# A graph attention layer: TensorE's loop over heads rotated, its bank-clearing products dropped

### What does this kernel compute?

```python
# x: 8192 x 256 f32, adj: 8192 x 8192 int32, W: 256 x 256, att: 4 x 128
h = jnp.maximum(_layernorm(x, axis=-1), 0.0)
h = (h @ W).reshape(n, 4, 64)                       # 4 heads of 64
e_src = jnp.einsum('nhd,hd->nh', h, att[:, :64])
e_dst = jnp.einsum('nhd,hd->nh', h, att[:, 64:])
scores = leaky_relu(e_src[:, None, :] + e_dst[None, :, :], 0.2)
scores = jnp.where((adj > 0)[:, :, None], scores, -jnp.inf)
alpha = softmax(scores, axis=1)
out = x + jnp.einsum('ijh,jhd->ihd', alpha, h).reshape(n, 256)
```

### What was edited?

TensorE's program for the main stage only. The first body of head 0 stands ahead of a single loop over 31 heads; in each pass of it the three other bodies of head `g` come first and then the first body of head `g + 1`. The three other bodies of the last head follow the loop. The loop over row blocks is gone. The clearing products are dropped, and the first real product into each bank carries `start=True`, so that it overwrites the bank; the tile of zeros and its memset go too, and the count that others wait for goes from 7 to 6.

```diff
-        zerob = sb("zerob", [P, GW], bf16)
...
-            pool.memset(zerob[:, :], 0.0).then_inc(const_rdy, 1)
...
-            def body(ib, prep):
-                def at_body(odd, g, tb, first):
-                    n = g * NB + tb
...
-                            if first and tt == 0:
-                                hold(pe, out_rdy, g * 6 + (bank + 1))
-                                pe.matmul(acc[:, bank, 0:1], zerob[:, 0:P], zerob[:, 0:1], start=True,
-                                          stop=False, skip_group_check=True)
...
-                                    ins = pe.matmul(group(m, i), rows, wts[:, 2 * k + b, m, 0:GW], start=False,
-                                                    stop=False, skip_group_check=True)
...
-                with pe.Fori(0, H) as h:
-                    g = ib * H + h
-                    at_body(0, g, 0, True)
-                    with pe.Fori(1, NB) as tb:
-                        at_body(0, g, tb, False)
-            blocks(pe, body)
+            def body(g, tb, first):
+                n = g * NB + tb
...
+                        if first and tt == 0:
+                            hold(pe, out_rdy, g * 6 + (bank + 1))
...
+                                ins = pe.matmul(group(m, i), rows, wts[:, 2 * k + b, m, 0:GW],
+                                                start=first and tt == 0 and b == 0 and i == rows_in(bank)[0],
+                                                stop=False, skip_group_check=True)
...
+            body(0, 0, True)
+            with pe.Fori(0, NI * H - 1) as g:
+                with pe.Fori(1, NB) as tb:
+                    body(g, tb, False)
+                body(g + 1, 0, True)
+            with pe.Fori(1, NB) as tb:
+                body(NI * H - 1, tb, False)
```

More of the change, by code:

```diff
@@ L632, in _ @@
             dve.wait_ge(h_rdy, NR + 2)
-            dve.wait_ge(const_rdy, 7)
+            dve.wait_ge(const_rdy, 6)
             with dve.Fori(0, H * NCH // NPB) as c4:
@@ L784, in _ @@
                 pe.sem_inc(turned[s], 16 * (s + 1))
-            pe.wait_ge(const_rdy, 7)
+            pe.wait_ge(const_rdy, 6)
             pe.wait_ge(wext_rdy, KC + 1)
@@ L854, in _ @@
             ins.then_inc(zero_done, 1)
-            def body(ib, prep):
-                def at_body(odd, g, tb, first):
-                    n = g * NB + tb
[L859 to L868, removed]
-                            if first and tt == 0:
-                                hold(pe, out_rdy, g * 6 + (bank + 1))
-                                pe.matmul(acc[:, bank, 0:1], zerob[:, 0:P], zerob[:, 0:1], start=True,
-                                          stop=False, skip_group_check=True)
[L875 to L879, removed]
-                                    ins = pe.matmul(group(m, i), rows, wts[:, 2 * k + b, m, 0:GW], start=False,
-                                                    stop=False, skip_group_check=True)
-                            if tt == BT - 1 and bank < 5:
-                                ins.then_inc(bank_done, 1)
-                        ins.then_inc(steps, 1)
-                with pe.Fori(0, H) as h:
-                    g = ib * H + h
-                    at_body(0, g, 0, True)
-                    with pe.Fori(1, NB) as tb:
-                        at_body(0, g, tb, False)
@@ L892, in _ @@
-            blocks(pe, body)
+            def body(g, tb, first):
+                n = g * NB + tb
+                for tt in range(BT):
+                    s, k = tt // SLOTT, tt % SLOTT
+                    masks = plus[:, tt % NC, :], minus[:, tt % NM, :]
+                    hold(pe, plus_rdy, n * BT + (tt + 1))
+                    if k == 0:
+                        hold(pe, w_slot[s], n * 16 + 16)
+                    wts = wslot[:, s, 0:XB].bitcast(f16).rearrange("p (r m g) -> p r m g", m=2, g=GP)
+                    for bank in range(6):
+                        if bank == 3:
+                            hold(pe, masks_rdy, n * BT + (tt + 1))
+                        if first and tt == 0:
+                            hold(pe, out_rdy, g * 6 + (bank + 1))
+                        for b in range(2):
+                            for i in rows_in(bank):
+                                m = bank // 3
+                                mk = masks[m].rearrange("p (f b) -> p f b", b=2)
+                                rows = mk[:, i * P:(i + 1) * P, b].bitcast(f8)
+                                ins = pe.matmul(group(m, i), rows, wts[:, 2 * k + b, m, 0:GW],
+                                                start=first and tt == 0 and b == 0 and i == rows_in(bank)[0],
+                                                stop=False, skip_group_check=True)
+                        if tt == BT - 1 and bank < 5:
+                            ins.then_inc(bank_done, 1)
+                    ins.then_inc(steps, 1)
```

### What did one profiled run look like?

How to read it: one execution, slowest core, us unless ns; L and a number is a source line. 1 busy time by engine, 2 the same in 40 slices (tenths; PEclk the granted TensorE clock), 3 DMA queues, 4 the chain that set the end, 5 groups by cost and what they waited for, 6 DMA issues and landing times.

```text
span 2161.2 us, 93482 instructions
## 1 busy us (share of the span) xinstructions
PE 2019.8 (93%) x33816; PEld 1972.7 (91%) x33816; DVE 1889.4 (87%) x3196; ACT 1932.1 (89%) x2163; POOL 189.4 (9%) x207
## 2 busy tenths in 40 slices
PE   1775599999999999999999999999999999999998
PEld 1553399999999999999999999999999999999998
DVE  6677699999999999999999999999999999987775
ACT  1555699999999999999999999999999999999996
POOL 0001101111110001101010100001100111100000
PEclk9997799999999999999999999999999999999999
DMA  6884699999999999999999999999999999963332
GB/s 230 284 272 151 244 256 279 273 276 275 269 277 272 269 266 278 277 273 268 284 271 271 275 271 274 276 270 265 280 272 278 272 275 276 273 194 94 94 95 73
DMA packets 607768, 536.09 MB, mean 248 GB/s; under 512 B 256256, under 2 KB 520960, under 8 KB 607744
## 3 DMA queue, kind: packets, MB, share of 16 engines
q1 hardware_dynamic: 601600, 519.03, 83.8%
q0 software_dynamic: 6144, 16.79, 2.9%
HBM read 450.44 MB, written 26.54 MB: 221 GB/s over the span
## 4 chain that ended last, share of the span: by engine, by line
PE 87%; issue 4%; DVE 4%; ACT 2%; DVEq 1%; DMA 0%; POOL 0%; SPq 0%; ACTq 0%; POOLq 0%
PE acc L880 83%; DVE nat L535 2%; ACT accs L469 1%; PE acc L816 1%; PE acc L838 1%; PE tp L796 1%; PE acc L803 1%; DMA wslot<-pack 0%; ACT raw L423 0%; DVE minus L511 0%; DVEq L642 0%; DVEq L511 0%; PE acc L873 0%; DVE raw L656 0%; PE acc L843 0%
## 5 line engine op out<-in xcount | busy, mean ns | idle before, releaser
L445 ACT ACTIVATE plus<-srep,hbias 128x1024 int8<-128x1024 f32 x1664 | 1742.5, 1156 | 19.0 <-PE acc L880 15.8
L880 PE MATMUL acc<-wslot,plus 128*128 128x130 f16 x16384 | 1098.8, 220 | 0.0
L880 PE MATMUL acc<-wslot,minus 128*128 128x130 f16 x16384 | 1098.0, 220 | 0.0
L880 PEld LDWEIGHTS acc<-wslot,plus 128*128 128x128 fp8e5 x16384 | 971.5, 98 | 0.0
L880 PEld LDWEIGHTS acc<-wslot,minus 128*128 128x128 fp8e5 x16384 | 970.8, 98 | 0.0
L693 DVE SCALAR_TENSOR_TENSOR plus<-plus,wslot,adjT 128x512 uint32<-128x512 uint32 x1024 | 723.8, 745 | 76.3 <-DMA wslot<-pack 47.3
L701 DVE TENSOR_SCALAR minus<-plus 128x512 uint32<-128x512 uint32 x1024 | 401.5, 425 | 52.2 <-PE acc L880 51.4
L676 DVE TENSOR_SCALAR plus<-srep,wslot 128x1024 uint8<-128x1024 f32 x384 | 294.9, 768 | 50.9 <-DMA wslot<-pack 50.3
L542 DVE TENSOR_SCALAR nat<-raw 128x2048 uint8<-128x2048 int32 x224 | 273.3, 1220 | 3.3 <-DMA raw<-in_adj_dram 3.3
L355 POOL COPY hbias<-bias 128x64 f32 x30 | 13.5, 451 | 1474.8 <-DVE osb L762 1474.8
L469 ACT ACTIVATE accs<-acc 128x390 f32<-128x390 f32 (+1 forms) x198 | 73.2, 477 | 62.9 <-PE acc L880 62.9
(11 more groups left out here) (100 smaller groups left out, 543.2 us busy)
## 6 DMA issues: line engine op xcount, KB each, us to landing
raw<-in_adj_dram SPq DMA_DIRECT2D x516, 512.0 KB, 4.7
wslot<-pack SPq DMA_DIRECT2D x516, 275.0 KB, 4.3
srep<-srow SPq DMA_DIRECT2D x33, 512.0 KB, 4.7
pack<-wslot SPq DMA_DIRECT2D x16, 550.0 KB, 3.1
pack<-raw SPq DMA_DIRECT2D x16, 550.0 KB, 3.1
adjT<-in_x_dram SPq DMA_DIRECT2D x4, 2048.0 KB, 17.8
osb<-in_x_dram POOLq DMA_DIRECT2D x64, 128.0 KB, 5.2
out_dram<-osb POOLq DMA_DIRECT2D x64, 128.0 KB, 4.1
```

Source lines behind the costliest of these rows:

```text
L445: ins = act.activation(cm[:, :, b].bitcast(mybir.dt.int8), srep[:, odd, :], ACT.Identity, bias=hbias[:, odd, r + b:r + b + 1], scale=HUGE)
L880: ins = pe.matmul(group(m, i), rows, wts[:, 2 * k + b, m, 0:GW], start=False, stop=False, skip_group_check=True)
```

### How fast was the old version?

| | before |
|---|---|
| time, median of 3 runs | 2163.69 us (2162.78 to 2164.11) |
| profiled execution, its time / its span | 2162.76 us / 2161.2 us |
| TensorE products busy (PE) | 2019.8 us, 93% |
| TensorE weight loads busy (PEld) | 1972.7 us, 91% |
| VectorE / ScalarE busy | 1889.4 us / 1932.1 us |
| main products (line 880) in the chain that ended last | 83% |
| clearing products (line 873) | 192, 32.1 us busy |

### Did it help?

New time over old: 0.993, so faster.

With the change the kernel takes 2149.28 us (median of 6 runs, 2147.08 to 2150.42), the kernel before 2163.90 us (6 runs): a ratio of 0.993 with a 95% interval of 0.992 to 0.9941, 14.6 us less. The profiled execution of after has a span of 2148.3 us.

The account below looks back on a forecast made before the run. The prediction took TensorE's own stream to bound the kernel: border stops 14.4 us plus clearing products 4.1 us, 18.5 us at most, less about 2.5 us residue, is 16 us; 2163.7 - 16 = 2148 us, range 2144 to 2157.

Parts of the forecast that it names:

- TensorE's own stream sets the end: Main stage: TensorE never lacks work; its weight loads stand still only at a head's first body, 25.4 us in 32 times.
- The stop as control work of loop ends in a row, more than the queued products cover: At head borders, two or three loop ends pile up ahead of one product: 0.38 us, or 0.84 with the block turn.
- The border stops: Stops at the borders of the 31 later heads, 14.4 us in all, which the change should hide.
- The clearing products: Six small products in each head's first tile; dropping them saves 32 x 0.13 = 4.1 us.
- The residue: Stop that may stay at each border from the inner loop's end: 0 to 0.1 us each, about 2.5 us taken off.
- ScalarE's slack, sought in its wait of 1.66 us a head: ScalarE waits about 1.66 us a head for TensorE, against 0.58 us each head loses, so the gain should stand.
- The case against: Stop belongs to inner loop's end or bank waits; new turn adds 0.4 us: 2163 us; within 0.2% 0.08, slower 0.04.

### Why was the prediction right?

**The main cause.** Before the change TensorE ran dry at each of the 31 later heads' starts, because its sequencer, which issues the products, had about 1.34 us of control work in a row there: the end of the inner loop, the turn of the loop over heads, three waits that were already satisfied and their registers (1.75 to 1.80 us where the loop over row blocks turned too). The 16 products issued ahead of it last only 0.92 us. The difference, 0.42 us at most borders and 0.83 to 0.88 us at those with the longer work, was lost: 15.7 us in all. The rotation leaves 0.90 us of control work at the border, which the queued products cover by a margin of only 0.02 us, and puts the outer turn (the jump back of the loop over heads) behind a whole body, where the control work is 1.05 to 1.09 us long and costs 0.13 to 0.17 us. In runs of their own (with plain copies in place of the DMA transposes, which alone left the time the same, ratio 1.0003) the rotation alone brought the kernel to 2152.35 us and the dropped clearing products alone to 2160.47 us, from 2165.08 us; both gave 2148.61 us.

**"TensorE's own stream sets the end": right.** Nothing else had to become faster: from 740 to 1150 us TensorE's products are busy for 410.00 of 410 us after the change (407.44 us before), and the main stage is shorter by what its stops lost.

**The stop as control work of loop ends in a row, more than the queued products cover: right, and it is the length that counts.** The rival reading, that the stop belongs to the clearing product in front of which the profile lists it, was tried by dropping those products alone: 25.4 us of issue waits stayed, to the tenth. That a loop's turn as such makes the stop was tried by four already satisfied waits at the border of the changed kernel: no loop differed, the control work there was 1.50 us, and 0.59 us a head came back, 2166.21 us. The same four waits in the middle of a body, where the control work was 0.75 us, cost nothing: 2147.96 us. In every case the stop is the length of the control work less 0.92 us.

The Trainium skill, "TensorE: Matmul & The Clock Gate", in "Architectural detail: the array is 16× 32×32, not 1× 128×128", gives TensorE's queue a depth of 64. If that counts instructions, 32 pairs of load and product would be queued, an estimate of 32 x 0.057 = 1.8 us, and the borders before would have stopped hardly at all; the traces here show a lead of 16 pairs, 0.92 us, and the measurement decides.

**The terms of the sum.** The border stops were forecast at 14.4 us, from idle times, and were 15.7 us: idle time leaves out the first 0.04 us of each stop, which the record of the load before it covers on paper. The clearing products were forecast at 4.1 us and cost that in the first tiles of the 31 heads. The residue was forecast at about 2.5 us, left at the border by the inner loop's end. That is the term that was off: at the border nothing is left, and the turn behind the first body, which the forecast called hidden, costs 4.5 us. The outer turn is not short enough to hide: its counter, a taken branch, two moves, the inner loop's start and two waits make at least 1.05 us, 0.13 us more than the queue holds. The errors in part cancel, and that is luck: 15.7 + 4.1 - 4.5 = 15.3 us in the trace, 16 us forecast, 14.6 us between the medians (2148 us forecast, 2149.28 us measured).

**ScalarE's slack, sought in its wait of 1.66 us a head: right in effect, wrong in place.** That wait, ahead of the copies of the banks, stayed at 44.8 us in 27 heads. ScalarE's time came out of its short waits before the compares, 12.5 us down to 1.5 us in the same stretch.

**The case against** named a new stop of 0.4 us at the outer turn with the old one staying. The new stop exists, at a third of that size, and the old one went. The waits on the banks, which it also blamed, stood at every head's start with the loops turned alone, and no stop was left there. Its sum of 2163 us does not follow from its words either: it takes 0.1 us for each new stop, and 0.4 us in 31 heads would give 2163.7 - 4.1 + 12.4 = 2172 us.

### What carries over to other kernels?

Count the sequencer's instructions between the last product before a loop end and the first behind it, time them, and compare with what is queued: here 16 products of 57 ns, 0.92 us. In these kernels control work below that cost nothing at either place where it was tried, and all above it was lost in full, since TensorE sets the pace there; so split it, with enough products in between, before removing any of it. Know the margin, too: at the new border it is 0.02 us, and one more wait there, 0.15 us, would by the same rule (an estimate) bring a stop of 0.13 us a head back. The instruction that the profile lists behind an issue wait is where the stop shows, not what makes it.

### What did the runs show of the hardware?

- In the main stages of before and after, a compare-and-branch of TensorE's sequencer lasts 67 to 83 ns when it falls through and 207 to 237 ns when it is taken; a wait whose semaphore has its value still takes 0.15 us from its start to the next instruction in these control runs, a register operation 0.09 to 0.20 us. The Trainium skill, "Advanced Engine Details and Errata", "Control Flow Timing", gives about 108 ns for a compare-and-branch; these records lie on either side of it.
- A product of one column with its weight load costs 25 ns in a full stream (0.15 us for six, 4.7 us in 31 heads, in the kernel with the loops turned and the clearing products kept). Behind a stop, in the kernel before, six of them made the first tile 0.12 to 0.13 us longer at most heads, 4.1 us in all.
